# Phase 1 in hand-written orders, and the last attention's queries made ahead of it instead of keys times query weights

## The edit

Phase 1 has no steps any more. The parts became functions of a batch, and each engine calls them in a list of its own, with some 150 to 190 calls. Waits that followed from the old order are written out, in PE's part by counting what it has issued (turned). Both halves of the old qz part (L962 and L973) are now one call, turn_qz. The waits of post are split: the weights of the sums wait for the exponentials alone.

At the start, R and the rows of batches 4 to 7 are loaded from ACT's queue instead of SP's, DVE centres the attention's weights after the first batch's statistics instead of after those of batches 1 and 2, POOL's masks stand later, and ACT keeps the first turned rows before the weights.

For the last attention, cWqP, the turned centred query weights, is kept in phase 1. After the last slots' scores PE multiplies it with each batch's XN2T (queries, L1088): ten batches in the drain of phase 1 in PSUM banks 0 and 1, six after the slot output product, in banks 6 and 7. ACT writes the result over XN2T (keep_queries, L562). Phase 2 takes the scores as XN2T times BDk, so the product L1089 and its copy As go. POOL makes the quotient before the masked keys of the step instead of after, and the keys wait for the scores two batches back. The masks of the experts are made within phase 1, and out_bias, which adds c_bo to the rows, is split 8 and 8 around LayerNorm 3's root instead of 6 and 10.

```diff
+QUERIES1 = 10
+BANK_Q = tuple(b % 2 if b < QUERIES1 else 6 + b % 2 for b in range(NB))
...
-            load(sp, w_attn, (W[:, AQ, :], a_Wq), (W[:, AK, :], a_Wk), row(BQ, a_bq), row(BK, a_bk), row(BV, a_bv),
-                 (Rrep[:, :], R.unsqueeze(0).broadcast_to([H, DH, DH])))
+            load(sp, w_attn, (W[:, AQ, :], a_Wq), (W[:, AK, :], a_Wk), row(BQ, a_bq), row(BK, a_bk), row(BV, a_bv))
...
-            for g in range(1, 4):
+            for g in (2, 3):
                 sp.dma_start(X[:, 4 * g:4 * g + 4, :], x_rows[:, 4 * g:4 * g + 4, :]).then_inc(x_in[g], 16)
...
-            load(sc, w_attn, (W[:, AV, :], a_Wv), (W[:, AO, :], a_Wo))
+            load(sc, w_attn, (Rrep[:, :], R.unsqueeze(0).broadcast_to([H, DH, DH])), (W[:, AV, :], a_Wv),
+                 (W[:, AO, :], a_Wo))
             sc.dma_start(X[:, 1:4, :], x_rows[:, 1:4, :]).then_inc(x_in[4], 16)
+            sc.dma_start(X[:, 4:8, :], x_rows[:, 4:8, :]).then_inc(x_in[1], 16)
...
+                sc.activation(cWqP[:, :], ps[:, 7, 3 * P:4 * P], ACT.Copy)
                 sc.activation(Ad[:, :], ps[:, 4, 0:HS], ACT.Copy).then_inc(su_act, 1)
...
+            def keep_queries(b):
+                wait(sc, q2p_ok, b + 1)
+                sc.activation(XN2T[:, b, :], ps[:, BANK_Q[b], 0:NT], ACT.Copy).then_inc(q2_ok, 1)
...
+            stats1(0); moments1(0); center_weights(); set_biases(); stats1(1); stats1(2); moments1(1); moments1(2)
...
+            rstd1(0); apply1(0); rstd1(1); apply1(1); rstd1(3); rstd1(5); apply1(2); apply1(3); add_bias(0)
+            add_bias(1); scale_features(0); other_masks(); apply1(4); scale_features(1); add_bias(2); rstd1(7)
...
+                pe.transpose(ps[:, 7, 3 * P:4 * P], Wt[:, 2, :], ident[:, :])
                 pe.matmul(ps[:, 4, 0:HS], Wt[:, 0, :], qbd[:, :], start=True, stop=True).then_inc(su_pe, 1)
...
+            def queries(b):
+
+                bank = BANK_Q[b]
+                wait(pe, ex_ok, NB)
+                wait(pe, q2_ok, b - 1)
+                pe.matmul(ps[:, bank, 0:NT], cWqP[:, :], XN2T[:, b, :], start=True, stop=True).then_inc(q2p_ok, 1)
...
+            turn_biases(); turn_weights(); turn_xn(0); feature_weights(); turn_xn(1); project(0); turn_xn(2)
...
+            queries(5); queries(6); slots(15); queries(7); queries(8); queries(9); slot_sums(4); slots_residual()
...
             last.then_inc(mid_pe, 1)
+            for b in range(QUERIES1, NB):
+                queries(b)
             def hidden_bias(g):
...
             hidden_bias(1)
+            wait(pe, q2_ok, NB)
...
-                    wait(pe, a_ok, b + 1)
+                    wait(pe, bdk_ok, b + 1)
+                    wait(pe, q2_ok, NB)
                     wait(pe, sx_ok, b - 1)
                     for j in range(2):
                         last = pe.matmul(ps[:, 2 + k, j * HS:(j + 1) * HS], XN2T[:, b, j * P:(j + 1) * P],
-                                         As[:, k, :], start=True, stop=True)
+                                         BDk[:, k, :], start=True, stop=True)
...
-                if live(t, 0):
-                    b, k = of(t, 0)
-                    wait(pe, bdk_ok, b + 1)
-                    wait(pe, a_ok, b - 1)
-                    wait(pe, vw_ok, b - 4)
-                    pe.matmul(ps[:, k, 0:HS], Wt[:, 2, :], BDk[:, k, :], start=True, stop=True).then_inc(ap_ok, 1)
...
-                if live(t, 0):
-                    b, k = of(t, 0)
-                    wait(sc, ap_ok, b + 1)
-                    wait(sc, sp_ok, b - 1)
-                    sc.activation(As[:, k, :], ps[:, k, 0:HS], ACT.Copy).then_inc(a_ok, 1)
...
-                    wait(pool, ap_ok, b - 1)
+                    wait(pool, sp_ok, b - 1)
                     pool.tensor_tensor(heads(BDk[:, k, :], S), under(kT[:, :, b], H), over(head8[:, :], S),
                                        ALU.mult).then_inc(bdk_ok, 1)
```

More of the change, by code:

```diff
@@ L353, in out_bias, with apply2 @@
+            def apply2(b):
+                k = b % 2
+                wait(pool, rs2_ok, b + 1)
+                wait(pool, tx2_ok, b - 1)
+                for j in range(2):
+                    last = pool.tensor_scalar(xn2[:, k, j, 0:L], X[:, b, j * P:j * P + L], nm2[:, k, j:j + 1],
+                                              rs2[:, k, j:j + 1], ALU.add, ALU.mult)
+                last.then_inc(xn2_ok, 1)
             def out_bias(first, end):
@@ L544, in _, with keep_slot_values @@
[L544 to L549 removed]
+            def keep_slot_values(b):
+                wait(sc, v2p_ok, b + 1)
+                wait(sc, pv_ok, b - 1)
+                sc.activation(V2s[:, b % 2], ps[:, 2, 0:2 * P].rearrange("p (j d) -> p j d", j=2),
+                              ACT.Copy).then_inc(v2_ok, 1)
@@ L756, in _, with moments1, norms @@
-            post(len(POST) - 1)
-            post_end(len(POST) - 1)
+            def moments1(b):
+                wait(ve, bn1_ok, b + 1)
+                for j in range(2):
+                    last = ve.bn_aggr(mv1[:, b, j, :], st1[:, b % 2, j, :])
+                last.then_inc(mv1_ok, 1)
+            def norms(b):
+                k = b % 2
+                wait(ve, den2_ok, b + 1)
+                wait(ve, qz_ok, b - 1)
+                ve.reciprocal(rz[:, k, :], den2[:, k, :]).then_inc(rz_ok, 1)
@@ L759, in _ @@
+            slot_heads(4); slot_outputs(4)
             ve.wait_ge(mid_pe, 1)
@@ L999, in _, with project, attention_out @@
-            post(len(POST) - 1)
+            def project(b):
+                k = b % 2
+                if b == 0:
+                    pe.wait_ge(su_act, 1)
+                wait(pe, xnT_ok, b + 1)
+                wait(pe, ex_ok, b)
+                for j in range(2):
+                    last = pe.matmul(ps[:, j, :], xnT[:, k, j * P:(j + 1) * P], Wproj[:, :], start=True, stop=True)
+                last.then_inc(proj_ok, 1)
+            def attention_out(b):
+                k = b % 2
+                wait(pe, qm_ok, b + 1)
+                wait(pe, kvm_ok, turned["kv"])
+                wait(pe, x2_ok, b)
+                turned["out"] += 1
+                for j in range(2):
+                    last = pe.matmul(ps[:, 6, j * P:(j + 1) * P], qm[:, k, j * P:(j + 1) * P],
+                                     qm[:, k, NT:NT + P], start=True, stop=True)
+                last.then_inc(out_ok, 1)
```

757 lines of the change are left out of this document (387 added, 370 removed).

## What the kernel has to compute

```python
x = x + linear_attention(layernorm(x))      # Wq, Wk, Wv, Wo; R in the feature map
xn = layernorm(x)
o = slots + mha(slots, xn, xn)              # d_Wq, d_Wk, d_Wv, d_Wo: softmax over 256 rows
h = layernorm(o) * ln_g + ln_b              # LayerNorm 3, expert e for slot e
u, g = silu(h @ W1[e] + b1[e]), silu(h @ Wg[e] + bg[e])
o = o + (u * g) @ W2[e] + b2[e]
x = x + mha(xn, o, o)                       # c_Wq, c_Wk, c_Wv, c_Wo: the last attention
```

## The kernel as it stood

| what | value |
|---|---|
| median of the runs | 212.34 us |
| the profiled execution | 212.29 us, of which its span is 210.6 |
| granted PE clock, mean over the span | 0.968 |
| busy: PE, POOL, DVE, ACT | 184.5, 143.4, 139.3, 113.9 us |
| moved by DMA | 18.23 MB, of which 15.84 MB read from HBM |

### Its profile

One profiled execution on the slowest core, in us unless ns is written; L12 is line 12 of the kernel. 1 busy time (PEld: TensorE's weight loads), 2 busy tenths in 40 slices (PEclk: granted clock), 3 DMA queues, 4 the chain that ended last, 5 costly groups with the idle time before them and its releaser, 6 DMA issues.

```text
span 210.6 us, 4581 instructions
## 1 busy us (share of the span) xinstructions
PE 184.5 (88%) x1434; PEld 141.0 (67%) x1434; DVE 139.3 (66%) x410; ACT 113.9 (54%) x295; POOL 143.4 (68%) x284
## 2 busy tenths in 40 slices
PE   0487889999999999999997877699759999999994
PEld 0334557788777788777786754134537899999993
DVE  0508777877668776774777444565336998888872
ACT  2204446786686876678765660055304666566651
POOL 2538597958898886877559691950027999996570
PEclk9999999999999999999999995579999999999999
DMA  5379927999960000000000000000000001110122
GB/s 149 71 213 368 338 68 247 340 372 321 376 159 3 0 2 3 2 3 2 0 3 0 2 3 0 0 3 0 3 0 0 2 29 48 51 53 34 42 78 75
DMA packets 19657, 18.23 MB, mean 87 GB/s; under 512 B 1273, under 2 KB 15442, under 8 KB 19634
## 3 DMA queue, kind: packets, MB, share of 16 engines
q1 hardware_dynamic: 18802, 17.29, 26.2%
q10 hardware_dynamic: 832, 0.66, 1.1%
HBM read 15.84 MB, written 2.10 MB: 85 GB/s over the span
## 4 chain that ended last, share of the span: by engine, by line
PE 73%; POOL 7%; DVE 5%; SPq 4%; issue 4%; ACT 3%; DMA 2%; DVEq 0%; POOLq 0%
PE ps L895 12%; PE ps L1106 7%; PE ps L954 6%; PE ps L1072 5%; PE ps L1015 4%; SPq L257 4%; PE ps L925 4%; PE ps L941 3%; PE ps L1096 3%; PE ps L903 3%; PE ps L979 3%; PE ps L1081 3%; PE ps L1089 3%; DMA X<-in_L_attn_x_dram 2%; PE ps L916 2%
## 5 line engine op out<-in xcount | busy, mean ns | idle before, releaser
L895 PE MATMUL ps<-Wproj,xnT 128*128 128x512 f32 x64 | 33.2, 643 | 2.7 <-DVE ex L702 1.1
L442 POOL TENSOR_TENSOR pr<-ft,rsm 128x256 f32<-128x256 f32 x32 | 19.4, 632 | 7.0 <-DVE rsm L822 7.0
L435 POOL TENSOR_TENSOR xnT<-xn,head 128x256 f32<-128x256 f32 x16 | 12.0, 755 | 16.6 <-DVE xn L801 16.4
L895 PEld LDWEIGHTS ps<-Wproj,xnT 128*128 128x128 f32 x64 | 11.3, 197 | 12.2 <-issue 9.6
L954 PE MATMUL ps<-XN2T,Ad 128*128 128x256 f32 x64 | 17.8, 400 | 0.0
L1106 PE MATMUL ps<-sq,prT 128*128 128x128 f32 x128 | 16.8, 275 | 0.0
L1072 PE MATMUL ps<-sq,XN2T 128*128 128x256 f32 x64 | 16.6, 381 | 0.0
L365 POOL TENSOR_SCALAR xn<-X,nm,rs 128x127 f32<-128x127 f32 x32 | 14.8, 473 | 1.3
L727 DVE BATCH_NORM_STATS2 st<-X 128x6 f32<-128x128 f32 x32 | 7.6, 280 | 12.1 <-DMA X<-in_L_attn_x_dram 12.1
L1106 PEld LDWEIGHTS ps<-sq,prT 128*128 128x128 f32 x128 | 15.5, 192 | 0.0
L373 POOL TENSOR_SCALAR xn<-X,nm,rs 128x127 f32<-128x127 f32 x32 | 15.0, 478 | 0.5 <-POOL aoT L334 0.2
(11 more groups left out here) (169 smaller groups left out, 531.2 us busy)
## 6 DMA issues: line engine op xcount, KB each, us to landing
W1s<-in_L_ffn_e_W_dram SPq DMA_DIRECT2D x4, 1024.0 KB, 8.4
Wgs<-in_L_ffn_e_Wg_dram SPq DMA_DIRECT2D x4, 1024.0 KB, 8.2
W2s<-in_L_ffn_e_W_dram SPq DMA_DIRECT2D x16, 256.0 KB, 8.2
out_dram<-V2s SPq DMA_DIRECT2D x16, 128.0 KB, 1.7
X<-in_L_attn_x_dram SPq DMA_DIRECT2D x3, 512.0 KB, 6.8
X<-in_L_attn_x_dram ACTq DMA_DIRECT2D x1, 384.0 KB, 3.9
X<-in_L_attn_x_dram ACTq DMA_DIRECT2D x1, 128.0 KB, 2.5
W<-in_L_ffn_e_b_dram SPq DMA_DIRECT2D x3, 32.0 KB, 1.9
```

Source lines behind the costliest of these rows:

```text
L435: pool.tensor_tensor(heads(BDk[:, k, :], S), under(kT[:, :, b], H), over(head8[:, :], S), ALU.mult).then_inc(bdk_ok, 1)
L442: last = pool.tensor_tensor(heads(at[:, k, j * HS:(j + 1) * HS], S), heads(ep[:, k, j * HS:(j + 1) * HS], S), over(rsm[:, k, j * H:(j + 1) ...
L895: last = pe.matmul(ps[:, j, :], xnT[:, k, j * P:(j + 1) * P], Wproj[:, :], start=True, stop=True)
```

## Forecast, written ahead of the run

The prediction took PE to bound mid-phase 1 and phase 2, starving at phase 1's ends. From 212.29 us: ramp -2.2, drain -1.2, tail +0.7, clock -3.4, phase 2 -1.3 and -3.6, sum -11.0, giving 201.3 us; range 198 to 204.5.

## Measured

The kernel now needs 4.8% less time.

The changed kernel took 202.14 us (median of four runs, 201.43 to 202.60) against 212.34: a ratio of 0.952, 95% interval 0.948 to 0.956. The forecast was 201.3 us. The profiled execution of the changed kernel took 202.60 us, its span 201.0, so against the profiled execution of before (212.29, span 210.6) it gained 9.69 us; the forecast's sum was 11.0.

What follows compares the result with a forecast made beforehand.

Steps and rivals of the forecast that it cites:

- phase 2, where the product's 0.43 us leaves every step: out(0) to out(11): 11 steps of 2.64 us at best, 0.03 a step allowed for POOL and DVE: -3.6 us.
- phase 2 stays at three microseconds: Rival for phase 2: POOL and DVE, just under PE, hold each other up; 204.9 us, chance 0.13.
- The start of the phase: Start of phase 2: scores(0) follows its masked keys without the product that opened the phase: -1.3 us.
- the slower rival: Phase 1, turn_xn2: POOL's fixed order starves PE in each of 16 batches; 217.3 us at 1.0 a batch, chance 0.05.
- The drain: project(15) to the end of scores(15): same operations plus two queries, 17.64 us against 18.87: -1.2 us.
- ramp and drain give nothing: Rival for the ramp and drain: the new orders only move the waits; 204.7 us, chance 0.10.
- the clock: Slot output product, LayerNorm 3's turn and first experts: PE no longer starves, clock stays at 2.4 GHz: -3.4 us.
- the queries beside LayerNorm 3: Queries 10 to 15: 2.6 us, with biases 3.55, under a wait of 3.52; a tie, costed at 0.
- the clock falls anyway: Rival behind phase 1: 3.4 is not won, queries and biases at half clock exceed their cover; 208.3 us, chance 0.10.
- the tail: End of scores(15) to the slot output product: eight queries make PE's work 7.28 us against 6.60: +0.7 us.
- the rows of batches 4 to 7 ... ACT issues them while it would wait for the weights: Ramp: these rows' load moves from SP's twenty-fourth place to ACT's last; DMA queues costed at 0, or 0.4 us uncovered.
- The ramp's -1.2: Start to project(4), forecast -2.2 us: project(0) 0.8 sooner, the 1.00 wait for Ad gone, 0.4 for smaller waits.

Runs made afterwards that it cites:

- the fillers in the kernel before: The kernel before the change with twelve 128x256 matmuls, whose result nothing reads, added on PE around the slot output product: 210.39 us, ratio 0.986.
- the other order of the tail: The change with seven queries ahead of the slot output product, five beside LayerNorm 3, four behind the experts, and ACT's last-slots copy ahead of query copies: 199.35 us.
- the additions held back: The change with POOL's last eight output bias additions held until DVE has written the last rows of hT: 202.31 us, ratio 0.952.
- the one with batch 1's rows first: The change with batch 1's rows loaded alone on SP's queue behind the three attention biases, batches 2 and 3 staying on ACT's: 202.05 us, ratio 0.950.

## Review

### Why the prediction was right, and where it was off

**Right in the mechanism:** phase 2, where the product's 0.43 us leaves every step. I allowed 0.03 a step for POOL and DVE, and none was needed: out to out is 2.64, 3.9 us in all, and one product added again gives 3.07. The rival "phase 2 stays at three microseconds" is out. The start of the phase, forecast at -1.3, gave 0.8 (masked keys to out(0), 11.32 us before and 10.49 after): POOL's keys for two batches and DVE's maxima still stand in a row there.

**Right: the drain and the slower rival.** The drain gave 1.9 where I took 1.2, so the rival "ramp and drain give nothing" is out. PE is busy 66.74 of 66.83 us in the middle, so POOL starves it in no batch, and the slower rival is out too.

**Right, but over-sized: the clock.** It stayed at 1.00 in the profiled execution, as forecast, and product and first experts took 1.0 + 2.1 us less of the 3.4. That the fall had another cause than PE's sparse use, which the prediction left open, the fillers in the kernel before rule out. But I had set the queries beside LayerNorm 3 at nothing: without any queries the clock falls, and still the end of the first two groups comes 0.8 us sooner after project(15). The rival "the clock falls anyway" wasn't out either: of the kernels with the same tail as the change, the profiled executions of three others show the clock at 0.50 behind the tail, which costs about one microsecond and not the 7.0 that I gave it, since it comes back to 1.00 within LayerNorm 3.

**The step that failed: "the rows of batches 4 to 7 ... ACT issues them while it would wait for the weights", costed at nothing.** On ACT's queue R's load now goes ahead of the weights and the 512 KB of batches 4 to 7 right behind the rows of batches 1 to 3. These land 6.0 us after their issue in place of 3.9, and project(0), forecast at 11.1, came at 12.79. With the loads put back it came at 10.91. In the other direction the early landing of batches 4 to 7 was worth more than I had seen: the new list on POOL needs them ahead of batch 2's rows, 5.04 us of wait. The ramp's -1.2 holds both.

**Mis-sized: the tail.** Its term, +0.7, was worked out from PE's work (7.28 us). It measured +1.55, 8.15 us with PE busy for 7.68. I had written that a late copy holds the query after next, but not that ACT's queue also holds the copy of the last slots behind queries' copies. In another order the same stage takes 6.04 us.

**Mis-sized: LayerNorm 3.** The tie came out at +0.7. The six queries took 3.50 us and not 2.6, since each of their two banks is free only after ACT's copy, and the turn began 4.04 us behind the product's end (3.64 with five queries there, in the other order of the tail). The other part was a DVE addition that took 0.82 us beside POOL's additions and 0.29 without them. The change had not moved these here: before it ten of them stood behind the root, and now eight. But before, DVE's addition lost little beside them:

```profile
132.84 7.00 POOL L357 TENSOR_TENSOR X<-X,c_bo_all 128x256 f32<-128x256 f32 x10
...
134.75 0.33 DVE L779 TENSOR_TENSOR qz<-kvm,vecT 128x128 f32<-128x128 f32 x1
```

It took 0.52 in the other order of the tail, with the same eight beside it; so the loss differs from one execution to the next by where it falls between POOL's, as in the rows of the additions held back. I had not looked at what stands beside DVE.

**Not forecast: -1.2 in the middle.** Every kernel with the new orders has 66.83 to 66.85 us there, and both with the old ones 68.03, with the clock at 1.00. In the groups by line the same 45 records of project take 595 ns each in place of 613, the scores 380 in place of 399, the key sums 280 in place of 298, while the turns of rows take up to 12 ns more. The order brought that, but which neighbours no run here separates; it stays open. This was luck: without it the profiled execution would have taken 203.8 us, still in the range of 198 to 204.5 but 2.5 above the forecast.

**The end:** forecast 0, measured +0.4, a wait for a store, which a third buffer takes away.

### What to carry to other kernels

When an order of work is changed together with the queue of a load, cost the two as one: ask of each engine's list which load its first entries need, and what the moved load now shares the queue with. Filling an engine's waits has two prices to set against each other, the clock that it holds and the copies that the filler needs on another engine's queue; put the copies that the chain needs first. A copy or an addition that costs nothing where it stands may slow the operation beside it, so moving it is only a gain where the neighbour isn't waited for.

### What the hardware showed that I had not expected

The ramp's products ran at half rate, 0.85 us for a piece of 128x512 in place of 0.43, though the granted clock reads 1.00 in these rows, as in the window of the change's project(0):

```profile
12.80:16.40 3.60, 3.60 (x7) 1.38 (x7) 0.09 (x1) 0.38 (x1) 3.60 (x8) 1.00 0.94 297
```

The column can't be relied on there, and the products' own durations tell the level. Matmuls of the identity ahead of them bring 0.43 (project(0) 1.88 us). In which product the rate rises differs between executions of the same code: project(1) took 1.96 us in the change's profile and 3.49 in that of the kernel with POOL's additions held back, with the same ramp, 1.5 us of the time. The Trainium skill, "TensorE: Matmul & The Clock Gate" (Part 1, on the warm-up budget), says that the moment of the rise varies from run to run; the traces agree.

Behind the tail the clock fell in some executions and not in others of kernels with the same order there. In the one with batch 1's rows first, the windows read:

```profile
123.00:124.00 1.00, 0.80 (x7) 0.83 (x8) 0.10 (x1) 0.06 (x1) 0.00 (x0) 1.00 0.00 0
124.00:125.00 1.00, 1.00 (x9) 0.88 (x9) 0.00 (x0) 0.00 (x0) 0.00 (x0) 1.00 0.00 0
125.00:126.00 1.00, 1.00 (x6) 0.91 (x5) 0.30 (x2) 0.00 (x0) 0.00 (x0) 0.51 0.00 0
```

while the change, with 0.82 and 1.00 from 124 to 126, kept 1.00. PE had no wait of a microsecond ahead of either. Of 26 runs of seven kernels with the change's tail, the mean clock was 0.998 or more in 21; of 16 runs of the three with the tail in the other order, in 14. That is no difference that these runs could show. With four queries moved away from LayerNorm 3 and the same tail it fell in four of four, though the fall comes ahead of the place that was changed, and without queries in four of four. What decides in a single run stays open; when it falls, it costs 0.9 to 1.5 us here.
